# Inverse transform of a convolution chain: kx first in four column tiles, then ky for an image pair on two row halves

**Trace summary.** The page is one execution under the profiler, slowest core; times in us unless marked ns, Lnnn a source line. Parts: engine busy times, 40 slices in busy tenths (PEclk is TensorE's granted clock), DMA queues, the critical chain, the costliest instruction groups (busy, mean ns, idle before and its releaser), DMA issues. The chain is left out here.

```text
span 5009.9 us, 127251 instructions
## 1 busy us (share of the span) xinstructions
PE 4596.1 (92%) x40360; PEld 3462.1 (69%) x40360; DVE 3458.7 (69%) x6123; ACT 2839.4 (57%) x5148; POOL 2727.3 (54%) x2842
## 2 busy tenths in 40 slices
PE   2799999559966999999999999998899999999999
PEld 2799999448865888888888888887544444444444
DVE  7355455456764777777777777776777777777777
ACT  1112122566653666666666666665467777777777
POOL 4000000129932888888888888887344444444444
PEclk9999999779987999999999999999899999999999
DMA  0557575766624555555555555554845555555555
GB/s 5 166 168 214 155 213 172 317 271 222 224 75 140 172 170 178 165 179 167 175 172 169 178 164 179 169 174 143 268 152 204 215 184 201 200 202 201 195 205 187
DMA packets 740809, 915.30 MB, mean 183 GB/s; under 512 B 45047, under 2 KB 686712, under 8 KB 703608
## 3 DMA queue, kind: packets, MB, share of 16 engines
q1 hardware_dynamic: 740732, 914.33, 54.9%
HBM read 636.05 MB, written 278.13 MB: 182 GB/s over the span
## 5 line engine op out<-in xcount | busy, mean ns | idle before, releaser
L1727 POOL TENSOR_TENSOR qz<-q,inv_den 128x512 f32<-128x512 f32 x512 | 649.5, 1268 | 699.6 <-ACT inv_den L1714 699.6
L1268 PE MATMUL mid_ps<-toeplitz,u 128*128 128x256 f16 x6144 | 758.4, 273 | 0.5 <-issue 0.5
L1280 PE MATMUL y_ps<-toeplitz,mid 128*128 128x256 f16 x6144 | 754.5, 273 | 0.6 <-DVE mid L1361 0.6
L1201 POOL TENSOR_TENSOR v_norm<-v,channel_scalars 128x512 f32<-128x512 f32 x512 | 532.3, 1040 | 388.2 <-DVE v L1354 388.1
L1268 PEld LDWEIGHTS mid_ps<-toeplitz,u 128*128 128x128 f16 x6144 | 580.8, 98 | 115.8 <-issue 51.3
L1280 PEld LDWEIGHTS y_ps<-toeplitz,mid 128*128 128x128 f16 x6144 | 601.1, 98 | 70.4 <-DVE mid L1361 0.8
L1354 DVE SCALAR_TENSOR_TENSOR v<-field_ps,channel_scalars,xin 128x512 f32<-128x512 f32 x512 | 384.4, 751 | 344.4 <-PE field_ps L1254 339.0
L1216 POOL TENSOR_TENSOR u<-v_norm,u 128x512 f16<-128x512 f32 x512 | 592.3, 1157 | 40.1
L1324 ACT ACTIVATE conv_junk<-xout 128x512 f32<-128x512 f32 x512 | 322.6, 630 | 502.5 <-DVE xout L1372 502.5
L1740 DVE TENSOR_SCALAR q_relu<-q_ps,layer_biases 128x512 f32<-128x512 f32 x512 | 384.3, 751 | 306.8 <-ACT q_exp L1704 306.5
L1682 PE MATMUL den_ps<-q,w_den 128*128 128x512 f32 x1024 | 529.5, 599 | 8.9 <-DVE q L1750 8.7
(11 more groups left out here) (260 smaller groups left out, 8479.4 us busy)
## 6 DMA issues: line engine op xcount, KB each, us to landing
quad<-in_x SPq DMA_DIRECT2D x512, 256.0 KB, 3.8
xin<-in_x SPq DMA_DIRECT2D x512, 256.0 KB, 3.8
x<-xout SPq DMA_DIRECT2D x512, 256.0 KB, 3.4
att_in<-x SPq DMA_DIRECT2D x128, 1024.0 KB, 6.8
out<-att_out SPq DMA_DIRECT2D x128, 1024.0 KB, 4.8
w_row<-in_w SPq DMA_DIRECT2D x32, 2048.0 KB, 10.8
toeplitz<-kernel_parts SPq DMA_DIRECT2D x128, 384.0 KB, 3.9
sample_rows<-x SPq DMA_DIRECT2D x32, 1024.0 KB, 5.9
```

Of the source, the lines that this page charges most:

```text
L1201: return nc.gpsimd.tensor_tensor(out[:].rearrange("p t w -> p (t w)"), v[k % 4][:].rearrange("p t w -> p (t w)"), by, ALU.mult)
L1268: last = nc.tensor.matmul(ps_m[k % 2][:, m, :], u[k % 2][:, f, t, P * m:P * (m + 1)], matrix_rows(j, 0, g, t), start=t == 0 and (f, g) == ...
L1280: last = nc.tensor.matmul(ps_y[k % 2][:, m, :], mid[k % 2][:, f, t, P * m:P * (m + 1)], matrix_rows(j, 1, g, t), start=t == 0 and (f, g) = ...
L1727: nc.gpsimd.tensor_tensor(qz[k % 4][:], q[k % 4][:], inv_den[k % 2][:], ALU.mult).then_inc(scaled, 1)
```

**Timings so far.**

- time, median of 3: 5038.81 us (5034.05 to 5040.33)
- profiled execution, its own time: 5011.69 us
- its span in the trace: 5009.9 us
- granted TensorE clock, mean: 0.972
- busy in the span: PE 92%, PEld 69%, DVE 69%, ACT 57%, POOL 54%
- stage `toeplitz_layer`, 1583 to 3482 us (1899 us): PE 1898.06, PEld 1623.96, DVE 1415.55, ACT 1166.80, POOL 1624.98 us busy; clock 1.00; DMA share 0.54
- stretch 1530 to 1583 us ahead of it: PE 10.98 us busy; clock 0.60

**Task.**

```python
# x: (4, 128, 256, 256) float32
x = x + L0(_gn(x))   # spectral layer, 32x32 modes, full mixing of channels, then a 128x128 matrix
x = x + L1(_gn(x))   # spectral layer, 64 x 33 modes, 4 heads:
    x_freq = rfft2(x)
    active = einsum('bhiXY,hioXY->bhoXY', x_freq[..., :64, :33], weight)
    out_freq = zeros_like(x_freq); out_freq[..., :64, :33] = active
    x_out  = irfft2(out_freq) + bias            # the change acts on this inverse transform
x = x + L2(_gn(x))   # long convolution along h and along w, per channel (Toeplitz matrices)
x = x + L3(_gn(x))   # linear attention over the pixels
```

**Patch.** The inverse transform changes its order. The modes are stored with (kx, re/im), 128 rows, on the partitions and ky = 1..32 along the free axis, and the transform along kx comes first: for a pair of images 12 matmuls on 128 rows, each of them 32 columns wide, on the four column tiles of the array; the result is 128 x 256 in place of 128 x 512, with (image, re/im, ky) on the partitions. The transform along ky then takes each image of the pair on its own half of the rows (64 rows, re/im x 32 ky), into its own PSUM bank: 12 matmuls for the pair, and 4 more that add the part of ky = 0, which depends on h alone. That part is made once ahead of the stage (`const_rows`), stored, and loaded for each channel as four rows on each half, by two DMAs. `modes_to_rows` becomes `modes_to_columns`, with 8 entries of 16 turned modes on 128 rows in place of 16 on 66 rows, and 2 entries for ky = 0.

```diff
-    by_ky = np.zeros((P, 2 * W))
-    by_ky[:RI] = np.block([[np.cos(ty), np.sin(ty)], [-np.sin(ty), np.cos(ty)]])
-    by_kx = np.concatenate([np.cos(tx), -np.sin(tx)], 0)
-    both = TABLE_SCALE * np.concatenate([by_ky, by_kx], 1)
+    cos_x, sin_x = np.cos(tx), np.sin(tx)
+    by_kx = np.stack([np.concatenate([cos_x, sin_x], 1), np.concatenate([-sin_x, cos_x], 1)], 1).reshape(P, 2 * H)
+    by_ky = np.concatenate([np.cos(ty[1:]), -np.sin(ty[1:])], 0)
+    const = np.zeros((2, KX, 2, W))
+    for pair in range(2):
+        const[:, 2 * pair:2 * pair + 2, pair] = 1.0
+    both = TABLE_SCALE * np.concatenate([by_kx, np.tile(by_ky, (2, 1)), const.reshape(P, 2 * W)], 1)
...
+        columns = [sb(f"mode_columns{j}", [P, C, 2, 2, K0], F16) for j in range(B // 2)]
+        const = sb("const_columns", [P, 2, B, C], F16)
+        const_rows = sb("const_rows", [P, 2, B // 2, 2, H], F16)
+        inv_x = sb("inverse_by_kx", [P, 2, H], F16)
...
+        first_half = [(b, n) for b in range(B // 2) for n in range(GROUPS_Y)]
+        second_half = [(b, n) for b in range(B // 2, B) for n in range(GROUPS_Y)]
+        CONST, CONST_ROWS = len(first_half), len(first_half) + 1
+        turns = first_half + [CONST, CONST_ROWS] + second_half
...
+                if e == CONST:
+                    pe.wait_ge(scales, B)
+                    for b in range(B):
+                        last = nc.tensor.matmul(held(e)[:, b, :], by_mode[:, b, :, 0], diag[:, b, :], start=True, stop=True)
+                elif e == CONST_ROWS:
+                    pe.wait_ge(kept, CONST + 1)
+                    flat = held(e)[:].rearrange("c k o -> c (k o)")
+                    for b in range(B):
+                        for f, g in PRODUCTS:
+                            last = nc.tensor.matmul(flat[:, H * b:H * (b + 1)], const[:, f, b, :], inv_x[:, g, :],
+                                                    start=(f, g) == (0, 0), stop=f == 1)
...
+                    for y in range(WIDE):
+                        last = nc.tensor.matmul(held(e)[:, y, :], by_mode[:, b, :, 1 + WIDE * n + y], diag[:, b, :],
...
+            for e in range(len(turns)):
+                sc.wait_ge(turned, e + 1)
+                if e == CONST_ROWS:
+                    nc.scalar.activation(out(e, 0), in_columns(e), ACT.Copy, scale=1 / TABLE_SCALE).then_inc(high, 1)
+                else:
+                    nc.scalar.copy(out(e, 0), in_columns(e)).then_inc(high, 1)
...
+                if e == CONST_ROWS:
+                    for pair in range(B // 2):
+                        last = nc.vector.scalar_tensor_tensor(out=out(e, 1)[:, :, pair], in0=in_columns(e)[:, :, pair],
+                                                              scalar=1 / TABLE_SCALE, in1=out(e, 0)[:, :, pair],
+                                                              op0=ALU.mult, op1=ALU.subtract)
+                    last.then_inc(kept, 1)
+                else:
+                    nc.vector.tensor_tensor(out(e, 1), in_columns(e), out(e, 0), ALU.subtract).then_inc(kept, 1)
...
+        modes = [sb(f"channel_modes{j}", [P, B // 2, 2, 2 * K0], F16) for j in range(SETS)]
+        const = [sb(f"channel_const{j}", [P, H], F16) for j in range(SETS)]
+        rows = [sb(f"rows{j}", [P, 2, H], F16) for j in range(2)]
...
+            def load_const(i, j):
+                for m in range(2):
+                    src = lhs_const[bass.ds(i * SETS + j, 1), m].rearrange("o p t h -> (o p t) h")
+                    sp.dma_start(const[j][KX * m:KX * m + 4, :], src).then_inc(const_in[j], 16)
...
+            def modes_by_kx(i, k):
                 if k % 2:
                     return
                     pe.wait_ge(modes_in[j], i * 16 + 16)
                 pe.wait_ge(rows_kept, reusable(n, 3))
-                for m in range(2):
+                for f, g in PRODUCTS:
+                    for m in range(2):
+                        for ri in range(2):
+                            at = KX * m + K0 * ri
+                            last = nc.tensor.matmul(ps_r[k // 2 % 2][at:at + K0, 0, :],
+                                                    modes[j][:, b // 2, f, K0 * m:K0 * (m + 1)],
+                                                    inv_x[:, g, H * ri:H * (ri + 1)], start=(f, g) == (0, 0), stop=f == 1)
+                last.then_inc(rows_made, 2)
+            def modes_by_ky(i, k):
+                if k % 2:
+                    return
+                j, b, n = k // B, k % B, image(i, k)
+                if b == 0:
+                    pe.wait_ge(const_in[j], i * 32 + 32)
+                pe.wait_ge(rows_kept, done(n + 1))
+                pe.wait_ge(v_kept, reusable(n + 1, 2))
+                for t in range(HT):
+                    h = slice(P * t, P * (t + 1))
                     for f, g in PRODUCTS:
-                        for ri in range(2):
-                            last = nc.tensor.matmul(ps_r[k // 2 % 2][KX * ri:KX * (ri + 1), m, :],
-                                                    modes[j][0:RI, b // 2, f, KX * m:KX * (m + 1)],
-                                                    inv_y[0:RI, g, W * ri:W * (ri + 1)], start=(f, g) == (0, 0), stop=f == 1)
-                last.then_inc(rows_made, 2)
-            def modes_by_kx(i, k):
-                n = image(i, k)
-                pe.wait_ge(rows_kept, done(n))
-                pe.wait_ge(v_kept, reusable(n, 2))
-                for t in range(HT):
-                    for f, g in PRODUCTS:
-                        last = nc.tensor.matmul(ps_f[k % 2][:, t, :], inv_x[:, f, P * t:P * (t + 1)],
-                                                rows[k // 2 % 2][:, g, k % 2, :],
-                                                start=(f, g) == (0, 0), stop=f == 1)
-                last.then_inc(field_made, 1)
+                        for m in range(2):
+                            s = slice(KX * m, KX * (m + 1))
+                            nc.tensor.matmul(ps_f[(k + m) % 2][:, t, :], rows[k // 2 % 2][s, f, h], inv_y[s, g, :],
+                                             start=(f, g) == (0, 0), stop=False)
+                    for m in range(2):
+                        s = slice(KX * m, KX * (m + 1))
+                        last = nc.tensor.matmul(ps_f[(k + m) % 2][:, t, :], const[j][s, h],
+                                                const_row[s, W * (b // 2):W * (b // 2 + 1)], start=False, stop=True)
+                last.then_inc(field_made, 2)
...
-            side_by_side(pe, TURNS, NIMG, [(4, modes_by_ky), (1, along_h), (3, modes_by_kx), (0, along_w)])
+            side_by_side(pe, TURNS, NIMG, [(4, modes_by_kx), (1, along_h), (3, modes_by_ky), (0, along_w)])
...
-                nc.scalar.activation(rows[k // 2 % 2][:, 0], ps_r[k // 2 % 2][:], ACT.Copy, scale=1 / TABLE_SCALE)\
+                nc.scalar.activation(rows[k // 2 % 2][:, 0], ps_r[k // 2 % 2][:, 0], ACT.Copy, scale=1 / TABLE_SCALE)\
...
-                nc.vector.scalar_tensor_tensor(out=out[:, 1], in0=ps_r[k // 2 % 2][:], scalar=1 / TABLE_SCALE,
+                nc.vector.scalar_tensor_tensor(out=out[:, 1], in0=ps_r[k // 2 % 2][:, 0], scalar=1 / TABLE_SCALE,
...
-        rev, lhs = dram("reversed_kernels", [2, C, LAGS]), nc.dram_tensor("mode_rows_all", [B // 2, RI, C, 2, 2, KX], F16, kind="Internal").ap()
+        rev, lhs = dram("reversed_kernels", [2, C, LAGS]), nc.dram_tensor("mode_columns_all", [B // 2, P, C, 2, 2, K0], F16, kind="Internal").ap()
+        lhs_const = nc.dram_tensor("mode_const_all", [C, 2, B // 2, 2, H], F16, kind="Internal").ap()
```

More of the change, by code:

```diff
@@ L969, in _, with modes_to_columns @@
             link(stt(out=gains[:, 0:1], in0=total[:, 0:1], scalar=1 / KERNEL_SCALE, in1=top[:, 0:1], op0=ALU.mult, op1=ALU.mult))
-def modes_to_rows(nc, sem, a, spec, lhs, undo):
+def modes_to_columns(nc, sem, a, spec, lhs, lhs_const, undo):
     with ExitStack() as ctx:
@@ L983, in modes_to_rows @@
         total = sb("mode_totals", [P, B])
-        rows = [sb(f"mode_rows{j}", [P, C, 2, 2, KX], F16) for j in range(B // 2)]
+        columns = [sb(f"mode_columns{j}", [P, C, 2, 2, K0], F16) for j in range(B // 2)]
+        const = sb("const_columns", [P, 2, B, C], F16)
+        const_rows = sb("const_rows", [P, 2, B // 2, 2, H], F16)
+        inv_x = sb("inverse_by_kx", [P, 2, H], F16)
         WIDE, HELD = 16, 2
-        ps = [ctx.enter_context(nc.psum_tensor(f"rows_ps{j}", [P, WIDE, C], F32)) for j in range(HELD)]
@@ L988, in modes_to_rows @@
-        table, sized, scales, turned = sem("ident_loaded"), sem("modes_sized"), sem("mode_scales_made"), sem("rows_turned")
-        steps, high, kept, stored = sem("scale_steps"), sem("rows_high"), sem("mode_rows_kept"), sem("rows_stored")
+        ps = [ctx.enter_context(nc.psum_tensor(f"columns_ps{j}", [P, WIDE, C], F32)) for j in range(HELD)]
+        table, sized, scales, turned = sem("ident_loaded"), sem("modes_sized"), sem("mode_scales_made"), sem("columns_turned")
```

(87 more changed lines are left out.)

**Estimate beforehand.** TensorE was taken to bound the stage: 5039 - 159 (inverse transform) + 15 (waits) - 20 (ahead of the stage) = 4875 us. Range: near 4780 with perfect TensorE overlap, to 5057 if row halves do not overlap, more if column tiles gain nothing.

**Effect.** The kernel now needs 3.6% less time.

| | before | after |
|---|---|---|
| time, median | 5039.57 us (5034.05 to 5040.34, 4 runs) | 4849.76 us (4847.13 to 4874.38, 4 runs) |
| profiled execution | 5011.69 us | 4849.81 us |
| inverse transform and convolution stage, first to last matmul of the field step | 1583.4 to 3481.6, 1898.2 us | 1562.5 to 3316.3, 1753.8 us |

The ratio is 0.9637, 95% interval 0.9605 to 0.9668: faster by 190 us in the medians. The profiled executions differ by 162 us. The other 28 us go with a stretch at half clock in the forward transform, which the change does not touch; experiment 3 shows one. Some executions of either kernel have it and some do not.

What follows compares the result with a forecast made beforehand.

Steps and rivals of the forecast that it cites:

- 144 us for the stage: Inverse transform and convolution stage: 159 us saved over 256 pairs, with 15 us taken off for waits.
- main step: Inverse transform on TensorE: matmuls on different column tiles or row halves overlap, 1.46 us a pair in place of 2.08.
- TensorE bounds the stage: Stage where the change acts: TensorE busy for 1898 of 1899 us, 3.71 us an image, the other engines following it.
- these splits shorter by half: Row splitting on VectorE and ScalarE in the stage: shorter by half, which only helps; no time counted.
- Column tiles: Step along kx: 12 matmuls a pair on four column tiles at 42 ns each, 0.50 us.
- Row halves: Step along ky: 16 matmuls a pair on two row halves, overlapping, at 60 ns each, 0.96 us.
- The strongest way to the other side: Step along ky: row halves run one after another at 108 ns, 1.73 us a pair, total 5057 us; no chance given.
- 15 us for waits: Stage: GpSimd at 3.24 us an image comes close to TensorE's new 3.40, so some waits appear, 15 us lost.
- 0.62: Inverse transform on TensorE: microseconds saved a pair, from 2.08 to 1.46, 159 us for 256 pairs.
- 20 us ahead of the stage: Ahead of the stage: ten entries remain of 16, each passing ScalarE then VectorE, 1.9 + 2.3 us; about 20 us saved.

Runs made afterwards that it cites:

- experiment 3: The changed kernel with the row splits of ScalarE and VectorE as long as before, the second copy unused: 4873.47 us (4846.76 to 4875.32).

**Why the prediction was right.**

The forecast was 4875 us; measured were 4849.76 us. The main cause of the gain is TensorE's time for the two steps of the inverse transform in the stage that it bounds: 1.42 us a pair of images in place of 2.08, less 0.1 us for one more switch of the array. That is 0.56 x 256 = 143 us; from its first matmul to its last the stage went from 1909.9 to 1767.6 us, 142 us less. A further 20 us came ahead of the stage, and 28 us of the 190 between the medians are clock and not the change. The forecast had 144 us for the stage and 20 ahead of it. Its main step held: parts of the array work at the same time. Several of its smaller terms did not, and that the sum came so close is in part luck, as told below.

**That TensorE bounds the stage.** Right, and after the change too: TensorE's matmuls are busy for 1751 of 1753.8 us, from the first to the last of the field step. With four of the pair's matmuls left out that stretch fell by 56 us, just what the field step got shorter by (256 x 0.22 us). With the splits on ScalarE and VectorE put back to their old length (577 and 691 ns for 364 and 424) it took 1753.4 us against 1753.8. The forecast had these splits shorter by half; they are shorter by under 40%, at no cost.

**Column tiles, 0.50 us forecast for the kx step.** It takes 0.44. The forecast took 42 ns for each matmul, as a cost of issuing it. The runs show another count: a step costs as many turns of 108 ns (the distance from one full matmul to the next) as the busiest part of the array has matmuls, three here, and 0.1 us for leaving the tiled mode. Before, six turns and 0.13 gave 0.78. That the four tiles run at the same time is seen in the starts: with the three matmuls of each tile put in a row, four matmuls, one for each tile, start within 0.05 us, none in the 0.07 us behind it, then the next four, and the step takes 0.46 us.

**Row halves, 0.96 us forecast for the field step.** It takes 0.98: eight turns of 108 ns, and 0.11. The strongest way to the other side, that row halves run one after another, is out: with the 8 matmuls of one half put ahead of the 8 of the other, the step took 1.44 us and the stage 116 us more, and even then the last four of the one half ran beside the first four of the other. With four and four in turns it took 1.00 us.

**Switching.** Left out of the sum, though the timeline of before had it: twelve full matmuls take 1.31 us ahead of full ones and 1.40 ahead of the step on column halves (2504.93 to 2506.33). The field step now is on row halves, so the switch into it costs 0.1 us a pair, 26 us in all. The Trainium skill, TensorEngine Tiling (Array Packing), Key Properties, says that a change of tiling mode drains TensorE. The trace agrees in place, and gives the size, 0.1 us on the way in and 0.11 to 0.13 us on the way out.

**15 us for waits, as GpSimd comes near.** They did not come as waits; GpSimd, at 3.24 us an image, was not the bound at 3.43 (1753.8 / 512) nor with the ky = 0 matmuls left out at 3.32 (1698.0 / 512). The allowance stood by chance where the 26 us for switching should have been. The two steps together gave 0.66 us a pair and not 0.62, 10 us more, and so gave back the rest: 144 us forecast for the stage, 142 measured.

**20 us ahead of the stage.** 20 measured, for the wrong reason. The chain ScalarE to VectorE was taken to set the pace, 4.2 us an entry, and six entries fewer of sixteen to give the 20 us; the entries ended only 5.7 us earlier. The matmuls that turn the modes now take weights of 128 columns that lie 33 elements apart, 326 ns a load, and TensorE sets the pace: it waited 0.2 us for the splits of the wide entries, while ScalarE and VectorE waited over 5 us ahead of each of the last ones. With weights that lie side by side the load took 192 ns and the turning 19.5 us less. What came in place of the forecast saving is the last store: the wait for it fell from 26.9 to 11.5 us, for about the same amount, once it went out from 128 partitions and not from 66. The two make 21 us, less 1 us that the steps behind them took more. The windows of the two waits (before, after; the last two numbers are DMA share and GB/s):

```profile
1537.60:1564.00 26.40, 0.00 (x0) 0.00 (x0) 0.00 (x0) 0.00 (x0) 0.00 (x0) 0.50 0.56 164
```

```profile
1532.00:1543.00 11.00, 0.00 (x0) 0.00 (x0) 0.00 (x0) 0.00 (x0) 0.00 (x0) 0.50 0.89 381
```

That the partitions are what made the store fast was read from the two traces and not tried alone; the length of a row changed with them, from 64 to 32 KB in each partition. The Trainium skill, DMA: Bandwidth & Descriptors, Why a DMA increments its semaphore by 16 and not by 1, says that a transfer uses the largest number of engines, up to 16, that divides the outermost sizes of both its sides; an estimate from it is 11 engines for 66 rows and 16 for 128. The DMA shares, 0.56 and 0.89, agree in direction, and the rate rose by more, 2.3 times for 1.5.

**The clock.** The sum began at the median of before, and so took as given what that median most likely holds: some executions of either kernel have a stretch of some 55 us in the forward transform in which TensorE runs at half clock. In one trace with it the work ahead of the stage took 25.7 us more. The timed executions of before at a mean clock of 0.971 to 0.973 took 5008 to 5015 us, those at 0.967 or 0.968 took 5033 to 5040, and one at 0.962 took 5063.91. The changed kernel took 4847 to 4850 us at 0.973 or 0.974 and 4874.38 at 0.968. Like against like the change is worth about 162 us, the difference of the two profiled executions, which have no such stretch; the forecast had 164.

**What to carry to other kernels.**

Count matmuls on tiles by the busiest tile: a block costs that many full turns, and about 0.1 us each for entering and leaving the tiled mode, so blocks on tiles should be long or lie together. The order inside a block matters only when more than about four in a row go to one part of the array. That blocks on tiles should lie together follows from the prices and was not tried. When a stage ahead of a barrier gets fewer but wider pieces, price its weight loads by their stride, and look at how its last store is laid out over the partitions; the part on the store was read from traces only.

**What the runs showed of the hardware.**

- Parts of the array run at the same time, and a later part starts while up to four matmuls of an earlier one are left. On the two halves of rows, 16 matmuls took 0.98 us alternating, 1.00 us four and four, 1.44 us eight and eight; on the two halves of columns, 12 took 0.78 us alternating and 1.03 us six and six; on four column tiles, 12 took 0.44 us alternating and 0.46 us three by three. All at N = 256, fp16, 2.4 GHz.
- Going from full matmuls to a step on tiles cost 0.1 us, and going back 0.11 to 0.13 us, for column halves, column quarters and row halves alike.
- An fp32 weight load of 128x128 took 192 ns with the elements side by side and 326 ns with a stride of 33 elements; the matmul with it went from 275 to 394 ns.
- In some executions TensorE's granted clock is at its lower level, 1.2 GHz, for one more stretch in the forward transform, some 55 us long in five of the six traces that have it, though TensorE had been busy: in one trace 33.2 of the 34.6 us up to 594.6 us, and all of the stretch itself. The same 54.6 us took 259 matmuls in place of 484. It began near 507, 595 (three times), 684 and 862 us (this one runs on into the next stage's low clock) in kernels that are the same up to there, and what sets it off is open.
